# A vision transformer tower with a mixture of experts: the residual enters the accumulation banks through the identity, and the last 64 columns come first

## The chip, the cores and the metric

One Trainium2 chip, all 8 NeuronCores. Each core computes 8 of the 64 images by itself with a copy of all weights; the cores don't speak with each other. The metric is the device time in microseconds of the slowest core.

## What is computed

The reference is a chain of layers on 64 images of 37 tokens with 192 features each: tokens from patches, an attention with biases, a quantized feed-forward layer, a second attention with erf weights, and a last layer that holds a third attention and a mixture of experts. Layers are added to the stream `h`. The change concerns the last of them:

```python
def _moe(x, Wrouter, W1, W2):
    logits = xf @ Wrouter                       # 8 experts, K = 2
    topk_w, topk_idx = jax.lax.top_k(logits, K)
    topk_w = jax.nn.softmax(topk_w, axis=-1)
    we = jnp.zeros((N, E)).at[jnp.arange(N)[:, None], topk_idx].add(topk_w)
    def body(acc, expert):
        W1e, W2e, we_e = expert                 # W1e 192 x 768, W2e 768 x 192
        h = jax.nn.gelu(xf @ W1e, approximate=False)
        return (acc + we_e[:, None] * (h @ W2e), None)
...
x = x + _attention(_layernorm(x, ln1_g, ln1_b), Wqkv, Wproj)
x = x + _moe(_layernorm(x, ln2_g, ln2_b), Wrouter, W1, W2)
h = h + x
```

So the output is h + x + the sum over the experts, and h + x is the residual that the title speaks of.

## The kernel before

A core's 8 images are four tiles (T = 4) of two images, R = 74 tokens each; N = 296 tokens in all. The layers up to the router work tile by tile, in an order that four tables written by hand (one for each engine) set. All engines run their own program and meet at semaphores; a wait blocks whatever stands behind it on its engine.

The expert stage comes last and treats all 296 tokens at once. Each of the 8 experts is computed for every token, with a weight of zero where it isn't chosen. An expert has six blocks (FM = 6) of 128 hidden features, so there are 48 blocks j. The float32 operands are split into a high part, rounded to float32r, and a low part, the rest, and only the products that matter are formed, in float32r. For a block:

- `up(j)` (TensorE, L782): five matmuls of 296 columns into bank j % 4, from xT and the parts e1h and e1l of the expert's first matrix.
- `gelu(j)` (ScalarE, L1073), `gate(j)` (VectorE, L1418, times the token's weight for the expert, which `shares(e)`, L808, spreads over 128 partitions in bank 6 or 7), `high(j)` (ScalarE, L1079: gh), `low(j)` (VectorE, L1425: gl, the rest).
- `down(j)` (TensorE, L791 to L796): five matmuls of 296 columns. Three add into bank 4 the first 128 output features; two add into bank 5 a set of 128 weight columns, which hold the high parts of the last 64 features and beside them their low parts. So bank 5's upper 64 partitions must be added to its lower 64 at the end.

`down(j)` follows `up(j + 8)` in TensorE's program (LAG = 8). The ring of gh and gl has three places, and X["down"], given by a block's last matmul, frees one. While this goes on, ScalarE (L985, L988) and GpSimd (L447, L452, L453) split the weights of expert e + 2, which DMAs from SyncE's queue brought.

The residual: `residual_sum(i)` on GpSimd (L460) forms hx = h + x1 for each tile, with tokens on partitions. `residual_turned()`, called in `up(0)`, turns it with eight TensorE transposes (L817) into banks 4 and 6; ScalarE copies these to resA and resB (L1083, L1085) before its first gelu. Banks 4 and 5 then start from nothing (`start=first`). The top-2 choice runs on VectorE beside the first up blocks; its result, `we`, is turned at j = 5 (L823).

The end: when the last block is done, VectorE adds bank 4 and resA into outA (L1437). ScalarE copies the upper half of bank 5 to lowB (L1103), VectorE adds bank 5's lower half to it (L1439) and then resB, into outB (L1441). SyncE writes outA (L347), then outB (L349), and waits for both.

## Time and profile before

| what | value |
|---|---|
| runs, unprofiled: median (lowest to highest) of 3 | 262.26 us (262.02 to 262.76) |
| the profiled execution | 262.23 us |
| its span on the slowest core, from the first to the last instruction | 260.4 us |
| spans of the eight cores | 256.8 to 260.4 us |
| TensorE busy, share of the span | 86% |
| VectorE, ScalarE, GpSimd busy | 60%, 48%, 44% |

The profile page shows the slowest core, here core 6. Times in the trace count from that core's first instruction. The "granted clock" is the share of TensorE's 2.4 GHz that the chip lets it run at: 1.00 is 2.4 GHz, 0.50 is 1.2 GHz, and a mean over a stretch lies between. A matmul's recorded duration holds its latency, and successive matmuls overlap, so what one costs is the distance between starts. A float32 matmul that isn't a transpose leaves two records. "SPq" is the queue of SyncE.

### The profile page before, as it was taken

What the parts mean: (1) busy time and instruction counts of PE and PEld (TensorE: products, weight loads), DVE (VectorE), ACT (ScalarE), POOL (GpSimd) and SP (SyncE); (2) the same over time, 40 slices, a digit from 0 to 9 for tenths busy, and PEclk for the clock granted to TensorE, in tenths of its full rate; (3) what the DMA queues carried; (4) which work ended last, traced back from release to release, by engine and by line L of the source; (5) the groups of instructions that cost most, each with busy time, mean ns of one, the idle gap of its engine ahead of it and who ended that gap; (6) DMA issues with size and microseconds to landing.
All of it is one profiled execution on the core that took longest, in us unless ns stands there. A gap on an engine that the chain in (4) does not pass through costs nothing.

```text
span 260.4 us, 4548 instructions; the slowest of 8 cores (256.8 to 260.4 us)
## 1 busy us (share of the span) xinstructions
PE 223.9 (86%) x1690; PEld 197.6 (76%) x1690; DVE 155.1 (60%) x369; ACT 125.9 (48%) x279; POOL 114.3 (44%) x157
## 2 busy tenths in 40 slices
PE   0967899899984669898889999949979999999994
PEld 0847758659961368696778999938979999999993
DVE  0043160129888845753964381596277899997574
ACT  1001137457159541913024992105766887685551
POOL 4175008050278621490540063161696888983000
PEclk9997799999999559999679995575879999999999
DMA  6999599500000000005000004100034442400001
GB/s 141 213 240 309 112 264 279 225 1 3 4 3 0 0 0 3 1 0 213 1 0 3 0 3 173 41 1 0 3 102 148 176 178 86 161 1 1 3 0 35
DMA packets 6677, 20.35 MB, mean 78 GB/s; under 512 B 1320, under 2 KB 3048, under 8 KB 6336
## 3 DMA queue, kind: packets, MB, share of 16 engines
q1 hardware_dynamic: 5840, 18.64, 22.8%
q0 software_dynamic: 384, 0.84, 2.0%
q10 hardware_dynamic: 432, 0.59, 0.9%
q8 instruction: 13, 0.21, 0.4%
q14 instruction: 8, 0.07, 0.1%
HBM read 19.84 MB, written 0.23 MB: 77 GB/s over the span
## 4 chain that ended last, share of the span: by engine, by line
PE 72%; DVE 11%; DMA 7%; ACT 3%; SPq 2%; issue 2%; POOL 1%; DVEq 0%; ACTq 0%; POOLq 0%
PE ps L782 13%; DMA w<-in_w_dram 7%; PE ps L524 6%; PE ps L680 6%; PE ps L525 5%; PE ps L791 3%; PE ps L528 3%; PE ps L529 3%; PE ps L796 3%; PE ps L792 3%; PE ps L795 3%; PE ps L793 3%; PE ps L612 3%; PE ps L741 2%; PE ps L717 2%; PE ps L600 2%
## 5 line engine op out<-in xcount | busy, mean ns | idle before, releaser
L1425 DVE TENSOR_TENSOR gl<-graw,gh 128x296 fp32r<-128x296 f32 x48 | 39.4, 821 | 9.6 <-ACT gh L1079 8.6
L447 POOL TENSOR_TENSOR e1l<-est,e1h 128x768 fp32r<-128x768 f32 x16 | 30.2, 1907 | 24.0 <-ACT e1h L985 23.9
L782 PE MATMUL ps<-xT,e1h 128*128 128x296 f32 x144 | 36.5, 318 | 0.0
L524 PE MATMUL ps<-xf,w 128*128 128x148 f32 x108 | 26.2, 328 | 4.2 <-DMA w<-in_w_dram 2.0
L1073 ACT ACTIVATE graw<-ps 128x296 f32<-128x296 f32 x48 | 20.1, 419 | 18.8 <-PE ps L782 18.7
L782 PE MATMUL ps<-xT,e1l 128*128 128x296 f32 x96 | 28.9, 311 | 0.0
L782 PEld LDWEIGHTS ps<-xT,e1h 128*128 128x128 f32 x144 | 26.7, 205 | 0.2 <-issue 0.2
L525 PE MATMUL ps<-xf,w 128*128 128x148 f32 x108 | 25.6, 324 | 0.0
L524 PEld LDWEIGHTS ps<-xf,w 128*128 128x128 f32 x108 | 20.0, 221 | 5.2 <-ACT xf L846 2.6
L379 POOL TENSOR_TENSOR vare<-mv,eps_ln 74x1 f32<-74x1 f32 x24 | 5.5, 229 | 40.6 <-DVE mv L1115 40.3
L1418 DVE TENSOR_TENSOR graw<-graw,ps 128x296 f32<-128x296 f32 x48 | 21.6, 452 | 2.7 <-PE ps L808 2.7
L1079 ACT CAST gh<-graw 128x296 fp32r<-128x296 f32 x48 | 20.9, 435 | 3.0 <-DVE graw L1418 2.1
L525 PEld LDWEIGHTS ps<-xf,w 128*128 128x128 f32 x108 | 20.0, 220 | 0.0
L782 PEld LDWEIGHTS ps<-xT,e1l 128*128 128x128 f32 x96 | 19.5, 203 | 0.0
L1172 DVE TENSOR_REDUCE peak<-ps 74x12 f32<-74x888 f32 x8 | 8.6, 1075 | 18.0 <-PE ps L575 9.9
L680 PEld LDWEIGHTS ps<-V,Pt 74*74 74x74 f32 x192 | 17.6, 184 | 2.0 <-DVE Pt L1316 1.9
L680 PE MATMUL ps<-V,Pt 74*74 74x17 f32 x192 | 17.8, 243 | 1.5 <-DVE Pt L1316 1.5
L397 POOL TENSOR_TENSOR V<-V,bv_t 74x768 f32<-74x768 f32 x4 | 6.7, 1679 | 26.1 <-ACT V L882 26.1
L453 POOL TENSOR_TENSOR e<-est,e 128x384 fp32r<-128x384 f32 x16 | 17.2, 1076 | 0.0
L791 PE MATMUL ps<-gh,e 128*128 128x296 f32 x48 | 15.6, 325 | 1.4 <-DVE gl L1425 1.4
L504 PE MATMUL ps<-wtok,xp 128*74 128x192 f32 x48 | 9.9, 376 | 6.4 <-DMA xp<-in_x_dram 6.4
L796 PE MATMUL ps<-gl,e 128*128 128x296 f32 x48 | 14.6, 304 | 0.0
(194 smaller groups left out, 533.9 us busy)
## 6 DMA issues: line engine op xcount, KB each, us to landing
est<-in_moe_dram SPq DMA_DIRECT2D x8, 768.0 KB, 4.7
est<-in_moe_dram SPq DMA_DIRECT2D x8, 576.0 KB, 5.7
w<-in_w_dram SPq DMA_DIRECT2D x1, 1152.0 KB, 10.4
win_in<-in_win_dram SPq DMA_DIRECT2D x1, 1024.0 KB, 7.8
w<-in_w_dram SPq DMA_DIRECT2D x5, 192.0 KB, 9.1
xp<-in_x_dram SPq DMA_DIRECT2D x3, 296.0 KB, 6.9
wtok<-in_wtok_dram ACTq DMA_DIRECT2D x3, 192.0 KB, 5.9
wo<-in_wo_dram SPq DMA_DIRECT2D x1, 576.0 KB, 17.6
```

Source lines behind the costliest of these rows:

```text
L447: nc.gpsimd.tensor_tensor(e1l[:, c, :], raw, e1h[:, c, :].bitcast(F32), ALU.subtract).then_inc(W["el"], 1)
L453: nc.gpsimd.tensor_tensor(e2[:, k, D + K1:2 * D], raw[:, :, 0:K0], e2[:, k, 0:K0].bitcast(F32), ALU.subtract).then_inc(W["el"], 1)
L524: nc.tensor.matmul(ps[:, bank, a:a + HALF], w[:, 0, c:c + 128], xf[:, 0, at], start=True, stop=False)
L525: return nc.tensor.matmul(ps[:, bank, a:a + HALF], w[:, 1, c:c + 128], xf[:, 1, at], start=False, stop=True)
L680: mm = nc.tensor.matmul(ps[0:R, 2 * i, n * (HE + 1):(n + 1) * (HE + 1)], Pt1[:, i, n * R:(n + 1) * R], V1[:, i, n, :], start=True, stop=True)
L782: mm = nc.tensor.matmul(ps[:, j % 4, 0:N], wt, xT[:, k, :], start=(n == 0), stop=(n == 4))
L791: nc.tensor.matmul(ps[:, 4, 0:N], w2[:, k, 0:K0], high, start=first, stop=False)
L796: mm = nc.tensor.matmul(ps[:, 5, 0:N], w2[:, k, K0:D + K1], low, start=False, stop=last)
L1073: nc.scalar.activation(graw[:, j % RING, :], ps[:, j % 4, 0:N], ACT.Gelu).then_inc(X["gelu"], 1)
L1079: nc.scalar.copy(gh[:, j % 3, :], graw[:, j % RING, :]).then_inc(X["gh"], 1)
L1418: nc.vector.tensor_tensor(graw[:, j % RING, :], graw[:, j % RING, :], ps[:, 6 + j // FM % 2, 0:N], ALU.mult).then_inc(X["gate"], 1)
L1425: nc.vector.tensor_tensor(gl[:, j % 3, :], graw[:, j % RING, :], gh[:, j % 3, :].bitcast(F32), ALU.subtract).then_inc(X["gl"], 1)
```

## The change

- hx gets 256 columns a tile. GpSimd fills the last 64 with zeros (`hxz`).
- `residual_turned()` is called in `up(2)` rather than `up(0)`. It forms the same turned residual by eight plain float32 matmuls, with hx as the weights and the identity as the moving operand, straight into banks 4 and 5; the second ones cover 128 partitions, of which the upper 64 get zeros. It opens both banks (`start=(i == 0)`), so all matmuls of `down` add. It waits for all four logits to be read, since bank 5 held one of them.
- The copies to resA and resB go, and the wait for resB ahead of the first `shares`.
- In `down(j)` the two matmuls of bank 5 come first. In the last block the second of them signals `ends`.
- The end: ScalarE copies lowB at `ends`, and outA out of bank 4 once all is done. VectorE has one add, bank 5's lower half and lowB into outB. SyncE writes outB first, then outA.

```diff
@@ -244,7 +244,7 @@
-        hx = put(r, "hx", [R, T, D], F32)
+        hx = put(r, "hx", [R, T, 2 * K0], F32)
@@ -261,8 +261,6 @@
-        resA = put(r, "resA", [128, N], F32)
-        resB = put(r, "resB", [K1, N], F32)
@@ -343,10 +341,10 @@
-            sp.wait_ge(X["out"], 1)
+            sp.wait_ge(X["outB"], 1)
+            sp.dma_start(t["out"][K0:D, :], outB[:, :]).then_inc(IN["out"], 16)
+            sp.wait_ge(X["outA"], 1)
             sp.dma_start(t["out"][0:K0, :], outA[:, :]).then_inc(IN["out"], 16)
-            sp.wait_ge(X["out"], 2)
-            sp.dma_start(t["out"][K0:D, :], outB[:, :]).then_inc(IN["out"], 16)
             sp.wait_ge(IN["out"], 32)
@@ -456,8 +454,10 @@
                 pool.wait_ge(A2["v"], 2)
+                if i == 0:
+                    nc.gpsimd.memset(hx[:, :, D:2 * K0], 0.0).then_inc(RT["hxz"], 1)
                 pool.wait_ge(A2["res"], i + 1)
-                nc.gpsimd.tensor_tensor(hx[:, i, :], h[:, i, :], x1[:, i, :], ALU.add).then_inc(RT["hx"], 1)
+                nc.gpsimd.tensor_tensor(hx[:, i, 0:D], h[:, i, :], x1[:, i, :], ALU.add).then_inc(RT["hx"], 1)
@@ -775,6 +775,7 @@
                     pe.wait_ge(RT["raw"], 2)
+                if j == 2:
                     residual_turned()
@@ -785,15 +786,17 @@
-                first, last = j == 0, j == E * FM - 1
+                last = j == E * FM - 1
                 pe.wait_ge(X["gl"], j + 1)
                 high, low = gh[:, j % 3, :], gl[:, j % 3, :]
-                nc.tensor.matmul(ps[:, 4, 0:N], w2[:, k, 0:K0], high, start=first, stop=False)
+                nc.tensor.matmul(ps[:, 5, 0:N], w2[:, k, K0:D + K1], high, start=False, stop=False)
+                mm = nc.tensor.matmul(ps[:, 5, 0:N], w2[:, k, K0:D + K1], low, start=False, stop=last)
+                if last:
+                    mm.then_inc(X["ends"], 1)
+
+                nc.tensor.matmul(ps[:, 4, 0:N], w2[:, k, 0:K0], high, start=False, stop=False)
                 nc.tensor.matmul(ps[:, 4, 0:N], w2[:, k, D + K1:2 * D], high, start=False, stop=False)
-                nc.tensor.matmul(ps[:, 4, 0:N], w2[:, k, 0:K0], low, start=False, stop=last)
-
-                nc.tensor.matmul(ps[:, 5, 0:N], w2[:, k, K0:D + K1], high, start=first, stop=False)
-                mm = nc.tensor.matmul(ps[:, 5, 0:N], w2[:, k, K0:D + K1], low, start=False, stop=last)
+                mm = nc.tensor.matmul(ps[:, 4, 0:N], w2[:, k, 0:K0], low, start=False, stop=last)
                 mm.then_inc(X["down"], 1)
@@ -801,7 +804,6 @@
                     pe.wait_ge(RT["select"], 1)
-                    pe.wait_ge(RT["resB"], 1)
@@ -812,10 +814,12 @@
                 pe.wait_ge(RT["hx"], T)
-                for c, (a, b) in enumerate(((0, K0), (K0, D))):
+                pe.wait_ge(RT["hxz"], 1)
+                pe.wait_ge(RT["raw"], T)
+                for c in range(2):
                     for i in range(T):
-                        tr = nc.tensor.transpose(ps[0:b - a, 4 + 2 * c, cols(i)], hx[:, i, a:b], ident[0:R, 0:R])
-                    tr.then_inc(RT["hxt"], 1)
+                        nc.tensor.matmul(ps[:, 4 + c, cols(i)], hx[:, i, c * K0:(c + 1) * K0], ident[0:R, 0:R],
+                                         start=(i == 0), stop=False)
@@ -1078,17 +1082,10 @@
-            def residual_out():
-                act.wait_ge(RT["hxt"], 1)
-                nc.scalar.copy(resA[:, :], ps[:, 4, 0:N])
-                act.wait_ge(RT["hxt"], 2)
-                nc.scalar.copy(resB[:, :], ps[0:K1, 6, 0:N]).then_inc(RT["resB"], 1)
-
...
-            residual_out()
@@ -1099,8 +1096,10 @@
+            act.wait_ge(X["ends"], 1)
+            nc.scalar.copy(lowB[:, :], ps[K1:128, 5, 0:N]).then_inc(X["lowB"], 1)
             act.wait_ge(X["down"], E * FM)
-            nc.scalar.copy(lowB[:, :], ps[K1:128, 5, 0:N]).then_inc(X["lowB"], 1)
+            nc.scalar.copy(outA[:, :], ps[:, 4, 0:N]).then_inc(X["outA"], 1)
@@ -1432,13 +1431,8 @@
-            dve.wait_ge(X["down"], E * FM)
-            dve.wait_ge(RT["resB"], 1)
-            nc.vector.tensor_tensor(outA[:, :], ps[:, 4, 0:N], resA[:, :], ALU.add).then_inc(X["out"], 1)
             dve.wait_ge(X["lowB"], 1)
-            nc.vector.tensor_tensor(lowB[:, :], ps[0:K1, 5, 0:N], lowB[:, :], ALU.add).then_inc(vector_own, own_v.one())
-            dve.wait_ge(vector_own, own_v.n)
-            nc.vector.tensor_tensor(outB[:, :], lowB[:, :], resB[:, :], ALU.add).then_inc(X["out"], 1)
+            nc.vector.tensor_tensor(outB[:, :], ps[0:K1, 5, 0:N], lowB[:, :], ALU.add).then_inc(X["outB"], 1)
```

TensorE's program where the expert stage begins, before (L756 is the router's last matmul, L817 the transposes of hx, L782 `up(0)` and `up(1)`):

```order
L756 MATMUL ps<-router_l,xT 74x8
L817 MATMUL ps<-ident,hx 128x74 x4
L817 MATMUL ps<-ident,hx 64x74 x4
L782 MATMUL ps<-xT,e1h_126 128x296 x2
L782 MATMUL ps<-xT,e1l_127 128x296
L782 MATMUL ps<-xT,e1h_126 128x296
L782 MATMUL ps<-xT,e1l_127 128x296
L782 MATMUL ps<-xT,e1h_126 128x296 x2
L782 MATMUL ps<-xT,e1l_127 128x296
```

And the same place with the change (L783 is the up line, L821 the identity matmuls):

```order
L756 MATMUL ps<-router_l,xT 74x8
L783 MATMUL ps<-xT,e1h_126 128x296 x2
L783 MATMUL ps<-xT,e1l_127 128x296
L783 MATMUL ps<-xT,e1h_126 128x296
L783 MATMUL ps<-xT,e1l_127 128x296
L783 MATMUL ps<-xT,e1h_126 128x296 x2
L783 MATMUL ps<-xT,e1l_127 128x296
L783 MATMUL ps<-xT,e1h_126 128x296
L783 MATMUL ps<-xT,e1l_127 128x296
L821 MATMUL ps<-ident,hx 128x74 x8
L783 MATMUL ps<-xT,e1h_126 128x296 x2
```

The eight instructions have moved behind ten up matmuls, and all eight are 128 wide.

TensorE's last block, before (L791 to L793 add into bank 4, L795 and L796 into bank 5):

```order
L791 MATMUL ps<-gh,e_169 128x296
L792 MATMUL ps<-gh,e_169 128x296
L793 MATMUL ps<-gl,e_169 128x296
L795 MATMUL ps<-gh,e_169 128x296
L796 MATMUL ps<-gl,e_169 128x296
L106 UNCONDITIONAL_BRANCH
```

With the change (L792 and L793 are bank 5's, L797 to L799 bank 4's):

```order
L792 MATMUL ps<-gh,e_169 128x296
L793 MATMUL ps<-gl,e_169 128x296
L797 MATMUL ps<-gh,e_169 128x296
L798 MATMUL ps<-gh,e_169 128x296
L799 MATMUL ps<-gl,e_169 128x296
L106 UNCONDITIONAL_BRANCH
```

The number of matmuls is the same, and bank 5 is complete three matmuls before the end.

## Rows read from the trace of the kernel before

**Rows 1.** Span and mean granted clock of each core.
```profile
core 0: 260.4 us, clock 0.895
...
core 4: 257.7 us, clock 0.901
...
core 6: 260.4 us, clock 0.893
```

**Rows 2.** Windows, core 6: length, busy (count) PE PEld DVE ACT POOL, clock, DMA share, GB/s.
```profile
200.00:210.00 10.00, 10.00 (x73) 9.65 (x72) 8.78 (x15) 7.48 (x18) 7.24 (x6) 1.00 0.39 139
```

**Rows 3.** Timeline of TensorE, core 6: start, us from first start to last end.
```profile
178.73 1.25 PE L817 MATMUL ps<-ident,hx 74*128 74x74 f32 x8
```

**Rows 4.** Timeline of TensorE, core 6, third attention: plain float32 matmuls, then transposes.
```profile
148.82 0.96 PE L741 MATMUL ps<-KT,Qz 128*74 128x74 f32 x12
149.62 0.55 PE L600 MATMUL ps<-ident,prob 74*74 74x74 f32 x6
```

**Rows 5.** Lines L817 (cores 0, 4) and L1437 (cores 0, 4, 6): when.
```profile
L817 PE MATMUL ps<-ident,hx x8: 329/329/383, 180.2 to 181.1; 74*128 74x74 f32 x4, 74*64 74x74 f32 x4
...
L817 PE MATMUL ps<-ident,hx x8: 329/330/388, 178.9 to 179.8; 74*128 74x74 f32 x4, 74*64 74x74 f32 x4
...
L1437 DVE TENSOR_TENSOR outA<-ps,resA x1: 467/467/467, 256.5 to 256.5; 128x296 f32<-128x296 f32 x1
...
L1437 DVE TENSOR_TENSOR outA<-ps,resA x1: 467/467/467, 253.8 to 253.8; 128x296 f32<-128x296 f32 x1
...
L1437 DVE TENSOR_TENSOR outA<-ps,resA x1: 467/467/467, 256.6 to 256.6; 128x296 f32<-128x296 f32 x1
```

**Rows 6.** Windows of one us: core 0 from 186, core 4 from 182.
```profile
186.00:187.00 1.00, 1.00 (x8) 1.00 (x8) 0.00 (x0) 0.91 (x3) 0.52 (x1) 0.84 0.00 0
...
182.00:183.00 1.00, 1.00 (x7) 1.00 (x7) 0.06 (x1) 0.57 (x2) 0.91 (x1) 0.69 0.00 0
```

**Rows 7.** Windows of two us, core 6, from 184 and 190 to 196.
```profile
184.00:186.00 2.00, 2.00 (x17) 1.95 (x16) 0.00 (x0) 2.00 (x5) 0.99 (x1) 0.94 0.00 0
...
190.00:192.00 2.00, 1.47 (x7) 1.47 (x8) 2.00 (x5) 1.35 (x3) 2.00 (x3) 0.77 0.01 4
192.00:194.00 2.00, 2.00 (x10) 2.00 (x10) 1.07 (x3) 1.08 (x4) 1.98 (x2) 0.50 0.41 71
194.00:196.00 2.00, 2.00 (x15) 2.00 (x15) 0.96 (x3) 1.37 (x4) 1.60 (x2) 0.88 0.99 403
```

**Rows 8.** TensorE's waits from 186 to 194: cores 0, 4, 6 (total, times, longest).
```profile
PE ps L791 <- DVE gl L1425: 1.2, 1, 1.2
...
PE ps L791 <- DVE gl L1425: 0.7, 1, 0.7
...
PE ps L791 <- DVE gl L1425: 1.4, 1, 1.4
```

**Rows 9.** Timeline of the end, core 6, all engines.
```profile
255.81 0.30 PE L792 MATMUL ps<-gh,e 128*128 128x296 f32 x1
...
256.22 0.30 PE L796 MATMUL ps<-gl,e 128*128 128x296 f32 x1
256.55 0.40 ACT L1103 COPY lowB<-ps 64x296 f32<-64x296 f32 x1 [1.62 <-PE ps L796]
256.55 0.47 DVE L1437 TENSOR_TENSOR outA<-ps,resA 128x296 f32<-128x296 f32 x1 [1.13 <-PE ps L796]
...
257.05 0.35 SPq L347 DMA_DIRECT2D out_dram<-outA  x1
257.48 0.46 DVE L1441 TENSOR_TENSOR outB<-lowB,resB 64x296 f32<-64x296 f32 x1
257.97 0.52 SPq L349 DMA_DIRECT2D out_dram<-outB  x1
```

**Rows 10.** DMA issues of the end, core 6: KB, us from issue to landing.
```profile
out_dram<-outA SPq DMA_DIRECT2D x1, 148.0 KB, 1.9
out_dram<-outB SPq DMA_DIRECT2D x1, 74.0 KB, 2.0
```

More of the change, by code:

```diff
@@ L295, in build_program @@
         A2 = signals("attn2", "q k qz kt v vo s less exp turn pt pv o ot oto op res")
-        RT = signals("router", "lo rh rl select hx hxt resB logits raw k2 ex we weT weTh weTl")
-        X = signals("experts", "web up gelu gate gh gl down lowB out")
+        RT = signals("router", "lo rh rl select hxz hx logits raw k2 ex we weT weTh weTl")
+        X = signals("experts", "web up gelu gate gh gl down ends lowB outA outB")
         vector_own, pool_own = sem("vector_own"), sem("pool_own")
```

## The prediction, made before the change was run

> **What bounds the kernel now.** I read the span and clock of all cores first, since the time is that of the slowest core. Cores 0 and 6 both end at 260.4 us and core 4 at 257.7 [rows 1]. The profiled execution took 262.23 us in all, 1.8 more than its span and 0.03 under the median of 262.26; the sum below is made against 262.23. Then the windows: in the expert stage TensorE has no idle time, 10.00 of 10.00 us from 200 to 210 at the full clock of 2.4 GHz [rows 2]. So whatever is added to or taken from TensorE before 250 us moves the end one for one, unless a wait takes it up.
>
> The change touches three places: the entry to the expert stage (some 178 to 192 us), the order inside each block, and the end (after 255.8 us). The number of expert matmuls is the same, and in the steady stretch the five matmuls of a block swap places without one of them waiting for something else, since all stand behind the same wait for gl. I cost that at nothing; the block's last matmul still gives the signal that frees gh and gl.
>
> **Term 1, the entry: more TensorE work.** Before, eight transposes of hx (L817) stand between the router and the first up block. Their group lasts 1.25 us [rows 3]: the last one's own 0.33, and seven steps of 0.13. The clock is 1.2 GHz there, so they hold up the queue by some 0.98 us. The new ones are plain float32 matmuls with the identity as the moving operand, 128 columns of hx as weights. The profile holds a pair of the same kind at the full clock: L741 (74 moving columns) shows two records for a matmul, 12 records for six matmuls in 0.96 us, which is 11 steps of 0.067 and a last record of 0.23; the transposes of L600, one record each, take six in 0.55, steps of 0.064 [rows 4]. So a matmul costs 0.133 us where a transpose costs 0.064. Eight matmuls instead of eight transposes add 8 x 0.069 = 0.55 us at full clock, and at half clock twice that, 1.1. If the clock rises at the same instant as now, work that is late by then is caught up at double speed, so 1.1 us of half-speed work delays the end by 0.55. I take +0.5. Bounds: 0, if PE's wait ahead of the first down block (1.4 us on core 6, 1.2 on core 0, but 0.7 on core 4 [rows 8]) shrinks by as much, and 1.1, if nothing is caught up.
>
> The Trainium skill (TensorE: Matmul & The Clock Gate, Terms) speaks against this part: it calls the transpose mode four times faster for float32. By it the term would be 8 x 3 x 0.123 = 2.9 us at half clock and 1.5 in its effect; the pair in rows 4 shows 2.1 times, and I go by the pair.
>
> The transposes' place matters beside their number. They now come after up blocks 0 and 1, whose operands are ready (xT, and expert 0's weights), so the unbroken run of full 296-column matmuls starts 0.98 us sooner. The new POOL memset of hx's 64 padding columns stands ahead of the four sums of hx; the transposes did not wait for those (no idle time is shown at their row [rows 3]), and TensorE now wants them two up blocks later, so I cost the memset at nothing. ScalarE loses two copies ahead of its first gelu, and nobody waits for them; with the identity matmuls between blocks 1 and 2, its third gelu comes about 1 us later, and with it GpSimd's low parts of expert 2, which have slack to the block that needs them.
>
> **Term 2, the entry: the clock.** From the first L817 to the first add of the output, the work is the same on all cores, yet it takes 180.2 to 256.5 = 76.3 us on core 0, 178.9 to 253.8 = 74.9 on core 4, and 178.7 to 256.6 = 77.9 on core 6 [rows 3, 5]. The granted clock tells why. It rises to 2.4 GHz at 186.3 on core 0 (mean 0.84 over the microsecond from 186: 0.32 us at half) and at 182.6 on core 4 [rows 6], that is 6.1 and 3.7 us after the first L817. On core 6 it rises at 184.2 and falls once more: 0.77, 0.50 and 0.88 over three stretches of 2 us from 190 to 196 [rows 7] hold 0.9 + 2.0 + 0.5 = 3.4 us at 1.2 GHz, right behind the longest wait of TensorE for gl [rows 8]. So an early rise is worth 76.3 - 74.9 = 1.4 us (of which 0.5 is the shorter wait for gl that came with it), and the second fall costs 77.9 - 76.3 = 1.6.
>
> Counted from the first up block, which follows the transposes by 0.98 us, the rise came after 5.1 us on core 0 and 2.7 on core 4. TensorE did the same before it on both: matmuls of 8 columns, transposes, then the unbroken run of up blocks. So there is an early rise and a late one, and which of them a core gets hangs on how far the run has come at some instant that isn't the kernel's. In the changed kernel the run starts 0.98 us sooner on every core, and plain matmuls follow it instead of transposes ahead of it. I therefore expect core 0 to get the early rise (-1.4), and on core 6 the stretch with the wait for gl to be less idle: GpSimd's and ScalarE's steps shift against the gate of block 0, and a wait of 0.7 to 1.0 instead of 1.4 would leave the clock up (-1.6). Bounds: 0, if nothing changes on the core that ends last; and -2.0, if rise and shorter wait both come fully.
>
> **Term 3, the end.** Before, the last matmul's record ends at 256.52; then come outA's add and the copy of lowB (0.47 and 0.40, side by side), the add into lowB and the add into outB (0.46 each), and outB's transfer is issued at 257.97 [rows 9]. After it: block 48 starts with the two matmuls of the last 64 columns, so these end where L792 ends now, 256.11. ScalarE copies lowB from 256.14 to 256.54, VectorE adds once, to 257.03, and SyncE issues outB's transfer (0.52 us) until 257.58. ScalarE copies outA behind lowB, from 256.56 to about 256.97, so outA is ready before SyncE is free; its issue starts at 257.6 instead of outB's at 257.97, and it lands 1.9 us later against 2.0 [rows 9, 10]. That is 0.37 + 0.1 = 0.45 us sooner. Bounds: -0.1, if the larger transfer, 148 KB, now lands behind the other one, and -0.7, if both issues take 0.35. What is late next is SyncE's queue, where outB's issue holds up outA's by 0.6 us.
>
> **Sum** for a core like 0: +0.5 - 1.4 - 0.45 = -1.35 us; for one like 6: +0.5 - 1.6 - 0.45 = -1.55. The slowest is then at 262.23 - 1.35 = **260.9 us**. This case's own range is 260.2 to 261.4.
>
> **Rivals.** A measurement of this kernel can tell some 0.3% (0.8 us) from no change.
> 1. The clock goes as before on the core that ends last. For it: two of these three cores got a late rise or a second fall, what decides isn't the kernel's alone, and with eight cores one that misses the early rise is enough. Then +0.5 - 0.45 = +0.05: 262.3 us. Chance 0.34.
> 2. The change doesn't shorten the end: outA, the larger transfer, is now the last one, and the two collide. With the clock as before: +0.5 - 0.1 = +0.4: 262.6 us. Chance 0.10.
> 3. Slower: a late core that keeps its clock today, as core 0 does through its wait of 1.2 us for gl, gets core 6's second fall, because the later low parts of expert 2 and ScalarE's later steps lengthen the wait. Price 1.6: 262.23 + 1.6 + 0.05 = 263.9 us. It decides where the wait ahead of the first down block grows from 1.2 to the 1.4 of cores 6. Against it: that wait starts from the gate of block 0, which moves by as much. Chance 0.08.
> 4. Slower: an identity matmul costs four transposes, not two: 8 x 0.37 = 2.9 us more at half clock, 1.5 in effect, so +1.5 - 0.45 = +1.05 without a clock gain: 263.3 us. It decides from 0.3 us for a matmul at full clock; L741 shows 0.133. Chance 0.04. It is the rule of the Trainium skill (TensorE: Matmul & The Clock Gate, Terms) on the transpose mode taken at its word.
>
> **How the numbers follow.** The forecast has 0.44; faster by over 0.3% is this case alone. Within 0.3% are rivals 1 and 2, 0.44. Slower is 0.12. The range starts at the forecast's low bound, 260.2, takes in rivals 1 and 2, and ends at 262.9, a little over rival 2; it leaves out rivals 3 and 4. The two cases that hold most of the chance lie 1.4 us apart, so the time named is that of the likelier one by a narrow margin.
>
> **What would show it.** Right: up block 0 starts where the router's last matmul ends; the new group of 16 records takes 1.0 to 1.1 us at full or 2.0 to 2.2 at half clock; from up block 0 to the last down matmul the late cores take some 75 us; the granted clock doesn't fall between the first down block and 250; one VectorE add stands behind the last matmuls, and outA's issue starts 1.05 to 1.1 us after the last matmul's end. Wrong: the clock of the slowest core rises 5 us or more after up block 0 starts or falls again (rival 1 or 3), the group takes over 3 us (rival 4), or outA lands over 2.2 us after its issue (rival 2).

## The result and the profile after

The changed kernel takes 264.98 us, median of 6 runs (263.65 to 266.69); the kernel before takes 262.14 beside it (6 runs, 260.35 to 262.76). The ratio is 1.0122, 95% interval 1.0072 to 1.0173. Two repeats below put it at 1.0021 (0.9990 to 1.0051) and 0.9988 (0.9954 to 1.0022). So there is no gain where one was forecast, and how large the loss is gets a paragraph of its own. (Ratios, means and the medians below leave out executions in which a whole die ran at a lower clock.)

Spans and clocks of the profiled execution (266.69 us), against [rows 1]:

```profile
core 0: 260.0 us, clock 0.879
...
core 3: 258.2 us, clock 0.893
...
core 5: 264.9 us, clock 0.858
```

The timeline of TensorE on core 5, at the entry of the expert stage. It answers to [rows 3]:

```profile
181.71 0.27 PE L756 MATMUL ps<-router_l,xT 128*74 128x8 f32 x1
181.84 0.84 PE L783 MATMUL ps<-xT,e1h 128*128 128x296 f32 x2
...
184.45 3.53 PE L821 MATMUL ps<-ident,hx 74*128 74x74 f32 x16
187.72 0.59 PE L783 MATMUL ps<-xT,e1h 128*128 128x296 f32 x1
```

Up block 0 follows the router's last matmul at once, as the diff says. But the group of 16 records lasts 3.53 us where eight transposes lasted 1.25, and no idle time stands in it. From its first start to the next up matmul's start it holds up the queue for 3.27 us (184.45 to 187.72), where the transposes held it up for 0.99 (178.73 to 179.72). The rows of line L821 on cores 5, 3 and 0 (durations least/median/most in ns, first and last start):

```profile
L821 PE MATMUL ps<-ident,hx x16: 327/421/421, 184.5 to 187.6; 74*128 74x74 f32 x16
...
L821 PE MATMUL ps<-ident,hx x16: 275/275/421, 181.0 to 183.2; 74*128 74x74 f32 x16
...
L821 PE MATMUL ps<-ident,hx x16: 327/421/421, 180.2 to 183.3; 74*128 74x74 f32 x16
```

From first to last start are 15 steps, 3.1 us: 0.21 us a record on cores 5 and 0. On core 3 most of them run at full speed (median 275 ns for 421). The windows say why; the clock is the third number from the end. Core 5, then core 0, then core 3:

```profile
190.00:192.00 2.00, 2.00 (x10) 2.00 (x9) 0.00 (x0) 1.81 (x4) 1.45 (x1) 0.50 0.00 0
192.00:194.00 2.00, 2.00 (x15) 1.88 (x14) 0.22 (x1) 0.87 (x3) 2.00 (x2) 0.75 0.00 0
...
184.00:186.00 2.00, 2.00 (x10) 2.00 (x9) 0.00 (x0) 0.89 (x2) 0.00 (x0) 0.50 0.00 0
186.00:188.00 2.00, 2.00 (x16) 1.95 (x15) 0.00 (x0) 1.71 (x4) 1.67 (x1) 0.81 0.00 0
...
182.00:184.00 2.00, 2.00 (x17) 2.00 (x17) 0.98 (x6) 0.00 (x0) 0.44 (x1) 0.93 0.00 0
```

Core 3 reaches 2.4 GHz at 182.3, in the middle of its group. Core 0 gets there only at 186.8, 9.3 us behind the router's last matmul (177.5), and core 5 at 193.0, 11.3 behind it (181.7). Before, core 0 got there 6.3 us behind it.

So I measure each core from the start s of the router's last matmul, which the change doesn't touch, to the span's end. The table is worked out from the starts of records and the clock's changes of two profiled executions of the kernel before (16 cores; the second is e5_before) and three of the changed one (24 cores; e6_after and e12_after below):

| kernel | clock rises | cores | s to the end of the span |
|---|---|---|---|
| before | +3.5 to +3.9 | 3 | 78.7 to 79.0 us |
| before | +6.0 to +6.3 | 7 | 80.3 to 80.4 |
| before | +5.6 to +5.8, falls again from +12.5 to +16 | 6 | 81.8 to 81.9 |
| changed | +4.0 to +4.1 | 3 | 79.9 to 80.0 |
| changed | +9.3 to +9.7 | 20 | 82.4 to 82.6 |
| changed | +11.3 | 1 | 83.2 |

The mean is 80.6 before and 82.2 after. The mix of the three kinds of core before differs from execution to execution, and the 80.6 hangs on it: in e9_swap below, which enters the stage as the kernel before does, six of eight cores have the second fall, and its mean is 81.5. The rows of the table don't hang on it. A second fall of the clock is gone, and a later rise has come on most cores. TensorE's wait for gl at the first down block is 0.8, 0.9 and 0.7 us on cores 5, 0 and 3 (for [rows 8]), and 0.7 to 0.9 on all 24:

```profile
PE ps L792 <- DVE gl L1424: 0.8, 1, 0.8
...
PE ps L792 <- DVE gl L1424: 0.9, 1, 0.9
...
PE ps L792 <- DVE gl L1424: 0.7, 1, 0.7
```

The end, on core 5 (for [rows 9, 10]), timeline and DMA issues:

```profile
260.97 0.40 ACT L1100 COPY lowB<-ps 64x296 f32<-64x296 f32 x1 [1.21 <-PE ps L793]
261.05 0.30 PE L799 MATMUL ps<-gl,e 128*128 128x296 f32 x1
261.40 0.41 ACT L1102 COPY outA<-ps 128x296 f32<-128x296 f32 x1
261.41 0.46 DVE L1435 TENSOR_TENSOR outB<-ps,lowB 64x296 f32<-64x296 f32 x1 [1.14 <-ACT lowB L1100]
261.89 0.52 SPq L345 DMA_DIRECT2D out_dram<-outB  x1
262.45 0.57 SPq L347 DMA_DIRECT2D out_dram<-outA  x1
```

```profile
out_dram<-outA SPq DMA_DIRECT2D x1, 148.0 KB, 2.0
out_dram<-outB SPq DMA_DIRECT2D x1, 74.0 KB, 2.1
```

The last matmul ends at 261.35 and the last issue starts at 262.45, 1.10 us later; before it was 257.97 - 256.52 = 1.45. So this part gives 0.35 us. From the last matmul's end to the span's end it is 3.55 to 3.58 us on the eight cores, against 3.88 to 3.89 before; single cores of the repeats need up to 3.71.

**Where the first comparison's size comes from.** Three of its runs have a core of clock 0.870 and the profiled one a core of 0.858, with spans from 262.9 to 264.9 us; in the 18 runs of the two repeats that count no core has less than 0.875. On the profiled one the trace shows the place. Windows of 6 us in the router, core 5 and then core 0:

```profile
168.00:174.00 6.00, 6.00 (x34) 5.27 (x34) 3.92 (x15) 0.53 (x2) 1.46 (x4) 0.50 0.01 1
...
168.00:174.00 6.00, 3.33 (x17) 2.27 (x16) 5.66 (x20) 0.90 (x5) 3.30 (x9) 0.78 0.00 1
```

Core 5 stays at 1.2 GHz from 158.9 to 193.0; core 0 has 3.4 us at 2.4 GHz in this window (169.7 to 173.1). Core 5's router ends at 181.7, the others' at 173.3 to 178.3. That is ahead of everything that the change moves on TensorE, and the mean of s is no later than before (177.3, 178.0 and 176.8 after; 178.0 and 177.2 before). Nor is a router without its stretch at 2.4 GHz peculiar to the changed kernel: core 6 of e10_end and core 7 of e7_plain below, whose program up to s is that of the kernel before, lack it too, with s at 179.1 and 177.8. One late core in eight is enough for the metric. Over the timed runs the mean of the eight spans says more than the slowest one: 258.0 to 258.3 us before on the four chips of the experiments, and 259.1, 258.7 and 258.4 in the three comparisons of the changed kernel. In the two repeats, where both kernels ran on one chip, that is +0.7 and +0.3. For the first comparison the cores of the kernel before are on record only for its profiled execution (258.7), so its +0.4 to +1.0 is less sure. All of this is less than the +1.6 of the table: the profiled executions of the two repeats have mean spans of 260.2 and 259.3 us, above the 258.7 and 258.4 of their own kernels' runs, so the average size in the timed runs is probably below the table's.

### The profile page after: what moved, and what is told of

It is laid out like the page before. It is cut to its first block, busy times and chain, and to the rows that moved or that the text cites. A ratio compares the mean times of both kernels' runs of the same rounds, so it can differ in the third digit from the quotient of the medians.

```text
span 264.9 us, 4561 instructions; the slowest of 8 cores (255.7 to 264.9 us)
## 1 busy us (share of the span) xinstructions
PE 232.6 (88%) x1698; PEld 203.9 (77%) x1698; DVE 154.6 (58%) x367; ACT 125.6 (47%) x278; POOL 114.8 (43%) x158
## 4 chain that ended last, share of the span: by engine, by line
PE 72%; DVE 11%; DMA 6%; ACT 3%; SPq 3%; issue 2%; POOL 1%; DVEq 0%; ACTq 0%; POOLq 0%
PE ps L783 13%; DMA w<-in_w_dram 6%; PE ps L524 6%; PE ps L525 5%; PE ps L680 5%; PE ps L717 3%; PE ps L792 3%; PE ps L528 3%; PE ps L529 3%; PE ps L793 2%; PE ps L612 2%; PE ps L799 2%; PE ps L798 2%; PE ps L741 2%; PE ps L797 2%; PE ps L600 2%
## 5 line engine op out<-in xcount | busy, mean ns | idle before, releaser
L1424 DVE TENSOR_TENSOR gl<-graw,gh 128x296 fp32r<-128x296 f32 x48 | 40.3, 840 | 7.0 <-ACT gh L1083 6.0
L783 PE MATMUL ps<-xT,e1h 128*128 128x296 f32 x144 | 37.0, 321 | 0.0
L524 PE MATMUL ps<-xf,w 128*128 128x148 f32 x108 | 26.8, 335 | 3.1 <-ACT xf L850 1.8
L783 PE MATMUL ps<-xT,e1l 128*128 128x296 f32 x96 | 29.4, 315 | 0.0
L783 PEld LDWEIGHTS ps<-xT,e1h 128*128 128x128 f32 x144 | 26.9, 206 | 0.2 <-issue 0.2
L525 PE MATMUL ps<-xf,w 128*128 128x148 f32 x108 | 25.7, 324 | 0.0
L524 PEld LDWEIGHTS ps<-xf,w 128*128 128x128 f32 x108 | 20.4, 226 | 4.2 <-ACT xf L850 2.6
L525 PEld LDWEIGHTS ps<-xf,w 128*128 128x128 f32 x108 | 20.3, 223 | 0.0
L783 PEld LDWEIGHTS ps<-xT,e1l 128*128 128x128 f32 x96 | 19.7, 206 | 0.0
L792 PE MATMUL ps<-gh,e 128*128 128x296 f32 x48 | 15.4, 321 | 0.8 <-DVE gl L1424 0.8
L514 PE MATMUL ps<-ident,y 74*128 74x74 f32 x32 | 5.6, 289 | 10.4 <-DVE y L1118 6.9
L799 PE MATMUL ps<-gl,e 128*128 128x296 f32 x48 | 14.4, 300 | 0.0
```

Of the source, the lines that this page charges most:

```text
L524: nc.tensor.matmul(ps[:, bank, a:a + HALF], w[:, 0, c:c + 128], xf[:, 0, at], start=True, stop=False)
L525: return nc.tensor.matmul(ps[:, bank, a:a + HALF], w[:, 1, c:c + 128], xf[:, 1, at], start=False, stop=True)
L783: mm = nc.tensor.matmul(ps[:, j % 4, 0:N], wt, xT[:, k, :], start=(n == 0), stop=(n == 4))
L792: nc.tensor.matmul(ps[:, 5, 0:N], w2[:, k, K0:D + K1], high, start=False, stop=False)
L799: mm = nc.tensor.matmul(ps[:, 4, 0:N], w2[:, k, 0:K0], low, start=False, stop=last)
L1424: nc.vector.tensor_tensor(gl[:, j % 3, :], graw[:, j % RING, :], gh[:, j % 3, :].bitcast(F32), ALU.subtract).then_inc(X["gl"], 1)
```

## The experiments

The theory (A): the change loses by its group of identity matmuls, which costs 3.1 to 3.4 us at half clock and holds the clock's rise back; the order in the block and the end cost nothing. "Ratio" is against the kernel before on the same chip, with its 95% interval; s is the start of the router's last matmul, and "s to the end" the time from it to the end of the span, in the mean of the eight cores of the profiled execution. (Where the expectations of e9_swap, e10_end, e11_first and e12_after say "to the last down matmul", their figures are those of s to the end: 80.5 and 80.7 before, 81.9 and 82.1 after.)

**Taking the group away, and moving it.** e1_none takes the call out; the first down block opens the banks, and the residual is missing from the output:

```diff
-                if j == 2:
-                    residual_turned()
-                last = j == E * FM - 1
+                first, last = j == 0, j == E * FM - 1
```

> The changed kernel without the eight identity matmuls (the residual is left out of the output; the first down block opens both banks). Theory A (the group of identity matmuls, 3.1 us at half clock, and the late rise of the clock behind it are the whole loss): without it the time falls from 265.0 to 260.5-261.5 us, and the clock rises within 5 us of up block 0 on most cores. Rival B (the order inside the block or the new end costs the time): stays at 264 us or more. Rival C (the place behind up block 1 matters, not the work): cannot be told from A here.

Measured: 260.20 us, ratio 0.9895 (0.9849 to 0.9942); from s to the end 78.9 us in the mean. The order in the block, the new end and GpSimd's fill with zeros are in this kernel, so they don't cost the time. In the stage the group is worth 82.2 - 78.9 = 3.3 us. One part of the expectation missed: the clock rises within 5 us of up block 0 on only three of eight cores (+3.3 to +4.1 behind s); on the other five it rises at +5.6 to +6.3, as on the late cores of the kernel before.

e2_gap moves the group into TensorE's wait ahead of the first down block:

```diff
-                if j == 2:
-                    residual_turned()
...
+                if j == LAG:
+                    residual_turned()
```

> The changed kernel with the same eight identity matmuls, moved from up block 2 to just before the first down block, where TensorE waits for gl. Theory A: they run at full clock there, 16 records of 0.112 us = 1.8 us, of which the wait of 0.8 to 1.4 us takes up a part, and the clock rises early as without them: 261.5-262.5 us. Rival D (they cost the same wherever they stand): 264.5-265.5 us.

Measured: 260.36 us, below the 261.5 to 262.5 expected; ratio 0.9921 (0.9888 to 0.9955), s to the end 79.4, so here the group costs 79.4 - 78.9 = 0.5 us. The timeline of TensorE on core 0:

```profile
184.79 0.30 PE L781 MATMUL ps<-xT,e1l 128*128 128x296 f32 x1
184.92 1.91 PE L819 MATMUL ps<-ident,hx 74*128 74x74 f32 x16
186.63 0.38 PE L790 MATMUL ps<-gh,e 128*128 128x296 f32 x1
```

The same 16 records take 1.91 us where core 5 above needed 3.53, and the down block follows without idle time: there is no wait for gl left. e1_none shows at this place what they replace:

```profile
185.23 0.41 PE L790 MATMUL ps<-gh,e 128*128 128x296 f32 x1 [0.73 <-DVE gl L1422]
```

**Making it cheap.** e3_turn writes transposes into the same banks at the changed kernel's place (the down matmuls get skip_group_check=True too), e4_turn_gap also moves them into the wait:

```diff
-                                         start=(i == 0), stop=False)
+                                         start=(i == 0), stop=False, is_transpose=True, skip_group_check=True)
```

> The changed kernel with eight transposes straight into banks 4 and 5 in place of the eight plain matmuls, at the same place (up block 2). Theory A: 8 x 0.123 = 0.98 us at half clock instead of 3.4, so 2.4 us less half-speed work (1.2 in effect) and most of the late rise gone: 261-262.5 us. Rival C (the place is what costs): the clock still rises 9 us after up block 0 on most cores, 264 us or more.

> Both: transposes straight into banks 4 and 5, just before the first down block. Theory A: 8 x 0.064 = 0.5 us at full clock inside TensorE's wait for gl, so nothing on the path; equal to the kernel without the group within 0.3 us, 260.5-261.5 us, the fastest that keeps the output. Rival D: 262 us or more.

Measured: e3_turn 260.87 us, ratio 0.9930 (0.9904 to 0.9955), s to the end 80.1; e4_turn_gap 259.55, ratio 0.9890 (0.9847 to 0.9933), on four runs, s to the end 78.7. Both are a little faster than expected. The eight records of e3_turn on core 2, at half clock:

```profile
L821 PE MATMUL ps<-ident,hx x8: 327/329/333, 178.7 to 179.6; 74*128 74x74 f32 x8
```

Seven steps in 0.9 us, 0.13 each: 1.0 us for the group in place of 3.4. Three of e3_turn's cores rise at +5.7 to +6.0 and fall again, as before (81.6 to 81.7 us to the end); the two kernels that fill the wait, e2_gap and e4_turn_gap, show no fall on any of 16 cores. All of e3_turn's rises, +3.1 to +3.9 and +5.7 to +6.3, are where e1_none has them without any group: 1.0 us of transposes at this place didn't move the rise.

The waits for gl fit the fall. In the kernels that enter the stage as before (before, e5_before, e9_swap, e10_end) and in e3_turn, the 19 cores that fall again waited 1.3 to 1.6 us at the first down block, the 12 that rise late and don't fall 1.1 to 1.3, and the early ones 0.7 to 0.8. The length of the wait alone doesn't decide it: three cores of e8_mid below waited 1.4 us and didn't fall.

**Control, repeat, and the group alone in the old kernel.** e5_before and e6_after are the two kernels unchanged. e7_plain is the kernel before with plain matmuls in the transposes' place, and e8_mid has the changed kernel's group at `j == 6`:

```diff
-                        tr = nc.tensor.transpose(ps[0:b - a, 4 + 2 * c, cols(i)], hx[:, i, a:b], ident[0:R, 0:R])
+                        tr = nc.tensor.matmul(ps[0:b - a, 4 + 2 * c, cols(i)], hx[:, i, a:b], ident[0:R, 0:R], start=True, stop=True)
```

> The kernel before, unchanged, as a control that shows where its cores stand. Every theory: ratio 1.00 within its interval. Theory A: from the router's last matmul to the end of the span its cores take 79-82 us, with the clock's rise 4 to 6 us after that matmul.

> The changed kernel, unchanged, beside the other runs on one chip. Theory A: 264-266 us; on most cores the clock rises 9 us or more after the router's last matmul and they take 82.4 us from there to the end, on the rest 4 us and 80. If the loss were an accident of the first profile, the rise would lie as in the kernel before and the time under 263.5 us.

> The kernel before with plain float32 matmuls in place of its eight transposes, at the same place ahead of up block 0, the same banks and copies. Theory A': what a record costs is set by the wider of weights and moving operand, 2 cycles for each column; so the 8 records with 128 weight columns take 0.213 us and the 8 with 64 weight columns 0.123 us at half clock, 2.7 us in all against 0.98, and the run of up blocks starts 1.7 us later: 263-264 us. Rival (my prediction's price, two transposes for any width): 8 x 0.25 = 2.0 us, all records alike at 0.123.

> The changed kernel with the group of identity matmuls at up block 6 rather than 2. Theory A: the clock has risen by then on nearly all cores, so the group costs 1.8 us at full clock and TensorE's wait for gl ahead of the first down block takes up next to nothing of it, since that wait starts after it: some 1.0 us over the kernel with the group in the wait (e2), 261.5-262.5 us. Rival E (only the distance to the wait matters, the clock does not): 264 us or more.

Measured: e5_before 0.9986 (0.9956 to 1.0017), e6_after 1.0021 (0.9990 to 1.0051), e7_plain 0.9996 (0.9966 to 1.0026), e8_mid 0.9998 (0.9958 to 1.0038). By the slowest core none of them can be told from the kernel before. The times expected of e6_after (264 to 266 us) and e7_plain (263 to 264) missed: 262.74 and 262.67. The rise in e6_after came as expected, +9.3 to +9.7 on seven cores. e8_mid's 261.69 is within the 261.5 to 262.5 expected: behind the rise but ahead of the wait, the group costs some 1.2 us more than in the wait, by the mean spans of the timed runs (257.6 against e2_gap's 256.4). By the mean of the eight spans e7_plain is 0.8 us longer than before (258.84 against 258.01), e6_after 0.7 longer (258.68), e8_mid 0.4 shorter (257.60). The rows of line L817 in e7_plain, core 1, for the windows 176.85 to 178.7 and 178.75 to 180, show the price of a record by its weight columns, at one clock and in one group:

```profile
L817 PE MATMUL ps<-ident,hx x8: 421/421/474, 176.9 to 178.5; 74*128 74x74 f32 x8
...
L817 PE MATMUL ps<-ident,hx x9: 329/329/421, 178.5 to 179.7; 74*64 74x74 f32 x8, 74*128 74x74 f32 x1
```

With 128 weight columns seven steps take 1.6 us (by the single starts 0.213 each, after the first), with 64 some 0.9 us (0.123 each). From its first start to up block 0 the group takes 3.1 us. Yet here the clock rises at +5.8 to +6.0 on five cores and at +7.2, +7.3 and +8.9 on three, and s to the end is 81.4: this shorter group, ahead of the up blocks, held the rise back on only three of eight cores.

**Order and end alone.** e9_swap is the kernel before with the new order in the block. e10_end adds the new end, but keeps the transposes, resA and resB; VectorE forms the first sum of outB, then outA, then the second of outB:

```diff
-            act.wait_ge(X["down"], E * FM)
+            act.wait_ge(X["ends"], 1)
             nc.scalar.copy(lowB[:, :], ps[K1:128, 5, 0:N]).then_inc(X["lowB"], 1)
```

> The kernel before with one part of the change: the two matmuls of the last 64 columns first in each down block. Theory A (all of the loss comes from the group of 16 records and the late clock behind it): nothing changes, ratio 1.000 within 0.003, from the router's last matmul to the last down matmul 80 to 81 us in the mean of the cores (80.5 to 80.7 before). Rival C (part of the first comparison's +2.9 us comes from the new order, e.g. because bank 5 is written first while ScalarE and VectorE work beside it): ratio 1.003 or more and a span of 0.5 us or more above before's in the mean of the cores.

> The kernel before with the new order and a new end that keeps the transposes and resA, resB: lowB is copied behind the block's first two matmuls, then VectorE adds outB's two sums and outA, and outB's transfer is issued first. Theory A: the stretch from the last matmul's end to the span's end shrinks from 3.88 us to about 3.5, the rest stays (80.5 to 80.7 us in the mean of the cores), ratio 0.9985 within 0.003. Rival C (the new order or the new end cost the time): ratio 1.003 or more.

Measured: e9_swap 1.0002 (0.9976 to 1.0028), e10_end 1.0004 (0.9980 to 1.0028). The order costs nothing that can be seen: e9_swap's s to the end is 81.5, above the 80 to 81 expected, but its cores take 80.3 us without and 81.8 to 81.9 with the second fall, as before, and the mean of its spans over the timed runs is 258.3 against 258.2. The end gives next to nothing while the residual is still to be added. Its timeline on core 0 says why:

```profile
256.12 0.30 PE L798 MATMUL ps<-gl,e 128*128 128x296 f32 x1
256.55 0.46 DVE L1439 TENSOR_TENSOR lowB<-ps,lowB 64x296 f32<-64x296 f32 x1 [1.21 <-ACT lowB L1105]
256.94 0.45 DVE L1441 TENSOR_TENSOR outA<-ps,resA 128x296 f32<-128x296 f32 x1
257.31 0.45 DVE L1443 TENSOR_TENSOR outB<-lowB,resB 64x296 f32<-64x296 f32 x1
257.41 0.35 SPq L347 DMA_DIRECT2D out_dram<-outA  x1
257.80 0.52 SPq L349 DMA_DIRECT2D out_dram<-outB  x1
```

VectorE still has three sums in a row, and the last issue starts 257.80 - 256.42 = 1.38 us behind the last matmul's end, against 1.45. The changed kernel's 1.10 needs the residual in the bank and ScalarE's copy of outA. I had expected 3.5 us from the last matmul's end to the span's end, and that missed: it is 3.82, against 3.88 before.

**The old place.** e11_first has the identity matmuls ahead of the first up block (the `if j == 2:` is gone); e12_after is the changed kernel a third time.

> The changed kernel with the identity matmuls at the transposes' old place, ahead of the first up block. Theory A: the group takes 3.1 to 3.4 us at half clock, up block 0 starts 3.2 us behind the router's last matmul instead of 0.1, and the clock rises some 6 to 9 us behind that matmul on most cores, as with the plain matmuls of before's kernel (5.8 to 8.8): 81 to 81.8 us to the last down matmul in the mean of the cores, against 81.9 to 82.1 in the changed kernel; ratio 1.000 to 1.004. Rival D (the place between up blocks 1 and 2 costs nothing of its own, only the records count): 82 us, as in the changed kernel.

> The changed kernel, unchanged, a third time, to settle the size of its loss: the first comparison gave a ratio of 1.0122 (1.0072 to 1.0173), the second 1.0021 (0.9990 to 1.0051), on another chip. Theory A prices it at +1.2 to +1.6 us from the router's last matmul to the last down matmul, less 0.3 at the end: +0.9 to +1.3 us, ratio 1.003 to 1.005, with the clock's rise 9 to 10 us behind the router's last matmul on most cores. Rival C (a cost beside these two, of 2 us and more): ratio 1.010 or more.

Measured: e11_first 263.61 us, ratio 1.0055 (1.0033 to 1.0076), s to the end 82.6 us: my 81 to 81.8 missed, rival D's 82 is nearer. The rise comes at +9.2 to +9.7 on six cores, as in the changed kernel. By the mean of the spans it is 1.2 to 1.5 us worse than e6_after and e12_after, so the place between up blocks 1 and 2 is the better of these two. Part of it is a wait that TensorE has only here (core 0, total, times, longest); line L820 is the group:

```profile
PE ps L820 <- ACT logits L1056: 0.3, 1, 0.3
```

e12_after: ratio 0.9988 (0.9954 to 1.0022), where I had expected 1.003 to 1.005; the rise comes at +9.3 to +9.7 on all eight cores of its profile, with 82.5 us to the end. The mechanism is there each time; its size in the metric is below what these repeats resolve.

**Doubling the group, late and early.** e13_double issues the group twice at its place, e14_gap_double twice in the wait (in both the residual goes in twice); e15_turn_gap repeats e4_turn_gap.

```diff
-                for c in range(2):
+                for n in range(4):
+                    c = n % 2
                     for i in range(T):
                         nc.tensor.matmul(ps[:, 4 + c, cols(i)], hx[:, i, c * K0:(c + 1) * K0], ident[0:R, 0:R],
-                                         start=(i == 0), stop=False)
+                                         start=(n < 2 and i == 0), stop=False)
```

> The changed kernel with its group of identity matmuls issued twice (the residual goes into the banks twice): 32 records of 0.213 us, 6.6 to 6.8 us at half clock. Theory A (the clock rises some 3.5 us behind the group's end, however long it is, so that all of the group is paid for at half clock): the rise moves from 9.3-9.7 to 12.7-13.1 us behind the router's last matmul and the last down matmul to 82.0 us and the end to 85.5 to 86 us behind it, against 82.4: +3.4 us, ratio 1.012 to 1.018. Rival E (the rise comes at its own instant and late work is caught up at double speed, which the prediction assumed): the rise stays at 9.3 to 9.7 and the end moves by half, +1.7 us, ratio 1.006 to 1.010.

> e2_gap's kernel with the group issued twice (the residual goes in twice), in TensorE's wait ahead of the first down block: 32 records of 0.112 us at the full clock, 3.5 us, of which the wait for gl hides 0.7 to 1.4. Theory A: the second half costs its own 1.7 to 1.8 us at full clock and nothing beside, so 81.1 to 81.3 us from the router's last matmul to the end against 79.4 in e2_gap; ratio 0.998 to 1.001. Rival F (the records themselves, not the half clock, hold the clock back): the clock falls or rises later here too, and the end moves by 3 us or more.

> e4_turn_gap's kernel again, transposes into the accumulating banks in TensorE's wait ahead of the first down block, on another chip. Theory A: 0.4 to 0.5 us of transposes at full clock hidden in the wait, 78.7 us or so from the router's last matmul to the end, ratio 0.989 within 0.003. Rival (the first ratio stood on four undisturbed runs and was luck): ratio 0.995 or more.

Measured: e13_double 266.00 us, ratio 1.0122 (1.0083 to 1.0162). The rows of its group (line L822) on core 1 and on core 3, and the window of core 1 that holds the rise:

```profile
L822 PE MATMUL ps<-ident,hx x32: 327/421/421, 179.8 to 186.3; 74*128 74x74 f32 x32
...
L822 PE MATMUL ps<-ident,hx x32: 275/275/421, 181.2 to 185.2; 74*128 74x74 f32 x32
```

```profile
188.00:190.00 2.00, 2.00 (x10) 2.00 (x9) 0.00 (x0) 1.86 (x4) 0.73 (x1) 0.51 0.00 0
190.00:192.00 2.00, 2.00 (x18) 1.95 (x18) 0.28 (x1) 1.48 (x4) 2.00 (x2) 1.00 0.00 0
```

Core 1 has s = 177.0. Its group ends some 9.6 us behind s, the clock rises at +13.0, and the span ends at +85.8: 3.4 us behind the changed kernel's late cores, at 3.4 us more work at half clock. So on these cores the longer group brings a later rise, and nothing is caught up. Cores 2 and 6 do the same (+12.7, +12.8). Rival E, which is what the prediction had assumed, falls there. But only three of eight cores go this way; the other five rise at +3.1 to +4.1, inside the group, and end at +81.6 to +83.3. Two of them, cores 4 and 7, fall again at the group's end (+7.2 and +6.5) for 3.4 us, though TensorE isn't idle; the windows of core 4 (s = 175.6):

```profile
180.00:182.00 2.00, 2.00 (x21) 2.00 (x19) 0.83 (x6) 0.00 (x0) 0.00 (x0) 1.00 0.04 8
182.00:184.00 2.00, 2.00 (x14) 2.00 (x13) 0.00 (x0) 0.39 (x2) 0.00 (x0) 0.71 0.00 0
184.00:186.00 2.00, 2.00 (x10) 2.00 (x9) 0.00 (x0) 1.89 (x4) 1.17 (x1) 0.50 0.00 0
```

e14_gap_double: ratio 1.0007 (0.9978 to 1.0037), s to the end 80.9 in the mean, 1.5 us more than e2_gap. Its 32 records start within 3.4 us, 0.11 each, and no clock falls on any core:

```profile
L820 PE MATMUL ps<-ident,hx x32: 230/275/275, 185.9 to 189.3; 74*128 74x74 f32 x32
```

That is near the price of 16 more records at the full clock (1.7 to 1.8 expected). Rival F falls for this place; the two cores of e13_double leave it open for a long group at the entry. The same 16 cost 3.4 us ahead of the rise on a late core.

e15_turn_gap: 259.08 us, ratio 0.9876 (0.9840 to 0.9912), s to the end 79.1, and no second fall on any core. The gain of e4_turn_gap holds: by the two ratios 2.9 to 3.3 us under the kernel before, with the whole computation.

## Why the prediction was wrong, step by step

**Term 1 was mis-sized, and its step failed.** I priced an identity matmul at 2.1 transposes, from L741 against L600 [rows 4]. L741's weights have 74 columns; the new ones have 128, and e7_plain shows that columns of the weights set the price: 0.213 us a record with 128, 0.123 with 64. A matmul has two records, so 0.43 us at half clock against the transpose's 0.123: 3.5 transposes. The term was to be +0.5 and the group 2.0 to 2.2 us at half clock. The group's 16 records make 3.4 us, and between the up matmuls around it it takes 3.27, which is 2.3 more than the transposes' 0.99; the prediction had 1.1 more. The form stood in the row that I read: "128*74" there are weights of 128 rows and 74 columns, "74*128" in the new group are 128 columns. The Trainium skill (TensorE: Matmul & The Clock Gate, Terms) calls the transpose mode four times faster for float32. The traces don't give four at either width, but 3.5 at 128 weight columns and 2.0 at 64 (e7_plain), so for this group the rule was nearer than my 2.1.

The second step in term 1 failed too: that work which is late when the clock rises is caught up at double speed, so that half of it counts. That supposes a rise that stays where it was. It came 3.3 us later on 20 of 24 cores, and on three cores of e13_double 3.3 later again. In the profiled executions the group costs 3.3 us of the stage (e1_none), and transposes in its place give back 2.1 (e3_turn, 82.2 - 80.1).

**Term 2 had the wrong sign.** I expected the earlier start of the up blocks to bring the early rise to cores like 0. The start came (+0.1 for +1.1), but the rise went from +6.2 to +9.3 or later on 21 of 24 cores. The prediction had set a sign of being wrong, and it was met: "the clock of the slowest core rises 5 us or more after up block 0 starts". Up block 0 to the last down matmul, which was to take some 75 us, takes 78.4 to 79.2 on the late cores. The other half, that the second fall on cores like 6 would go with a wait for gl of 0.7 to 1.0, came true: 6 of 16 cores fall before, none of 24 after, and the wait is 0.7 to 0.9. On a late core the terms are: 2.3 us more work at half clock; the rise 3.3 us later (in the mean 9.5 for 6.2), of which 2.3 are that same work, so 1.0 more at half clock, worth 0.5; less 0.35 at the end and some 0.3 for the shorter wait for gl. That sum is +2.15, and the table shows 82.4 - 80.3 = +2.1. Against a core that had the second fall it is +0.6, and in both profiled executions of the kernel before the slowest core is one with the fall (in the first, core 0 without a fall ends with it). I take this for the reason that the metric hardly moves in the repeats while the mechanism costs 2 us on other cores; it is argued from the table, and no run isolates it.

**Term 3 held, at three quarters of its size.** Predicted 1.05 to 1.1 us from the last matmul's end to outA's issue and -0.45 in all; measured 1.10, landing 2.0 us later (1.9 expected), so -0.33 in all: 3.55 us from the last matmul's end to the span's end against 3.88. The order in the block costs nothing that can be seen (e9_swap), as said.

**The rivals.** Rival 4 (an identity matmul costs four transposes, 263.3 us, chance 0.04) is nearest on the group: 2.9 us more at half clock, where 2.3 was measured; it got too small a chance, and it too counted only half of the work. Rival 1's 262.3 is near the two repeats, but that is luck: the clock doesn't go as before, and by the table a loss by the later rise and a gain by the lost fall nearly cancel on the late cores. Rivals 2 and 3 fall: outA lands 2.0 us after its issue, and no core falls again. The range ended at 262.9; the repeats' medians (262.74 and 261.95) lie inside it, by the same luck, and the first comparison's 264.98 outside.

What stays open: why the first comparison lies a whole per cent above the repeats. Its profiled execution has a core that was late ahead of the expert stage, in work that the change leaves alone; kernels with the old program up to there lose the router's stretch at 2.4 GHz too, but that the change has no part in how often a core is late isn't shown. Open also is what decides on one core between a rise at +4 and one at +9: both occur in one execution of one program. And it is open whether the rise moves by the group's own length: 1.0 us of transposes moved it by nothing, the 3.3 us group by 3.3 on most cores, the doubled one by 3.3 more on three of eight.

## What to carry to other kernels

Price a moved or new matmul from a row with the same number of weight columns, not only the same type: at one clock the records differed by 1.7 times between 64 and 128 columns. Work whose place is free belongs behind the clock's rise and into a wait of TensorE: in the profiled executions the same 16 records cost 3.3 us at the entry and 0.5 ahead of the first down block. And seeding an accumulating bank with a transpose keeps the gain of one sum at the end without the identity matmul's price.

## What the runs showed of the hardware

- A plain float32 matmul with 128 weight columns and 74 moving ones takes two records of 0.213 us at 1.2 GHz (256 cycles) and of 0.112 at 2.4; a transpose of the same shape takes one of 0.123.
- Between the up blocks, while the clock is still at 1.2 GHz, 16 records of this kind came with a rise at +9.3 to +9.7 instead of +6.0 to +6.3 (20 of 24 cores, and one at +11.3), and 32 with one at +12.7 to +13.0 (e13_double, cores 1, 2, 6); with eight transposes there it came at +3.1 to +3.9 or +5.7 to +6.3 (e3_turn), as without any group (e1_none). Begun at 2.4 GHz, 32 of them in a row didn't bring it down on any core (e14_gap_double), but where the rise fell inside the doubled group it went down again at the group's end on two of five cores (e13_double).
- A transposed write into a bank that later matmuls accumulate on gives the right sum (e3_turn, e4_turn_gap), with no copy, and in TensorE's wait it costs nothing that can be seen: s to the end is 78.7 and 79.1 (e4_turn_gap, e15_turn_gap) against 78.9 without the residual (e1_none).
- On eight cores of one execution the router ended at 173.3 to 181.7 us, with the same program; on the latest of them the clock stayed at 1.2 GHz in the router, where core 0 had 3.4 us at 2.4.
